# Gated two-axis Toeplitz convolution: order of stores, loads and small products changed at four joints between phases

## The chip, the cores and the metric

The kernel runs on one core of a Trainium2 chip. The metric is the time in microseconds (us) of one execution on the device; the median of three runs is taken. TensorE (PE, with its weight loads as PEld), VectorE (DVE), ScalarE (ACT) and GpSimd (POOL) compute; SyncE (SP) issues the DMAs. Each engine works through its own list of instructions in order, and they meet only at semaphores.

## The reference

x has 8 images of 64 x 64 places with 96 channels. Per place, `xn = x / (norm(x) / sqrt(96) + eps)`; `u = silu(xn @ u_w.T + u_b)` and `v = silu(xn @ v_w.T + v_b)` have 288 channels. Two small networks (three layers of 256, each preceded by the same normalising and a relu) give for every channel a row of coefficients per distance, one for the rows and one for the columns of the image:

```
out = tno(v, -3, rpe2 ...) + tno(v, -2, rpe1 ...)   # per channel, a Toeplitz product along each axis
out = u * out
return out @ o_w.T + o_b + shortcut
```

All of it is fp32; a product on PE is made of three, high and low parts of both operands (high x high, low x high, high x low).

## The kernel before, in words

The eight images are worked in two halves of four images. A half has 32 steps (`STEPS`); a step is 128 positions of each of 4 images, and 4 steps are a chunk (`CHUNKS` = 8).

**Phase A (half 0)** normalises x and projects it. POOL squares x (`square_a0`), DVE sums the squares and makes 1/norm in 14 small instructions, "pieces" (`sum_a0`, `norms_a0`, lines 698 to 720), POOL scales x (`scale_a0`, L463), PE transposes it (`transpose_x`, L1024), ACT copies out the high part xh (L570), DVE the low part xl (`low_x`, L790), PE projects it in four pairs of 6 products (`project`, L1035: two pairs for v, two for u), ACT applies silu (L574). In step t, PE transposes x of step t + 1 first. v stays in SBUF, u is stored to DRAM by SP (`store_u`, L323) from two places: u_out in odd steps, one slot of u_in in even steps. In the first chunks PE also makes the networks' products: per layer `rpe_sums` in the chunk's step 0, `rpe_spreads` (L992) in step 2, which needs DVE's r_diag (L735) at the end of that chunk's norms, and `rpe_layers` in step 3; all stand ahead of the step's projections. The start is special: two steps (`FIRST`) are loaded and normalised by themselves, DVE squares the first chunk, and PE runs 12, 34 and 8 warming transposes (`WARM`, L1067) around the first sums.

**Phase C (each half)** is the convolution, 36 units of 8 channels: SP loads the unit's runs of coefficients to a "stage" (`load_stage`, L346, two DMAs a unit), DVE spreads them out as toepA (L877) and toepB (L883), PE transposes v (L1109, evacuated by ACT to vt), multiplies along columns (L1122) and along rows (L1137); ACT brings y back into v's place. Of the last unit's y, DVE copies the crossing half (L918). During phase C of half 0, SP also loads x of half 1 chunk by chunk (`load_norms`), POOL squares it (L476) and DVE sums and normalises it (`sum_a1`, L741) between the toeplitz copies.

**Phases B** use the result: SP loads u (`load_u`, L318) into the four slots of u_in, POOL multiplies it by y ("gate", L530), PE transposes the product (L1048), ACT and DVE split it (L594 to L598, L934), PE projects it out (L1058, L1061), DVE adds the shortcut (L943). Phase B of half 0 also projects half 1's x (`body0`); phase B of half 1 does the output alone (`body1`). The four slots of u_in are also the places of the stages; the table `STAGE_PLACES` says which three serve in each half. Step 0's gate is split: the first 256 channels (`EARLY`) are gated before the last units are done, the rest after the crossing copy (`open_b`).

The order of all of it is written out by hand, per engine; the waits are counts of semaphores. The lines the change touches are in SP's list (`phase_a`, `phase_c`, `phase_b0`), POOL's opening and `open_b`, DVE's opening, its `phase_a` and `phase_c`, PE's `phase_a`, and the head of ACT's list. SP's order before, in the last chunk of phase A:

```
for r in range(CH):
    if last and r == 1:
        sp.wait_ge(a_stored, 32 * A_PARTS)
        for n in range(STAGES):
            load_stage(0, n)
    store_u(0, CH * c + r, u_tile(0, r), ua_stored[r % 2])
```

Of the kernel before, what the change touches and what calls it, by code (L numbers as in the profile page):

```python
# [33 lines left out]
D = 288  # L34
RPE, LAYERS = 256, 3
# [23 lines left out]
def tno_kernel(nc, x, x_eT, u_wT, u_b, v_wT, v_b, o_wT, o_b, pos_w, pos_b, lwT, lb, out_wT, out_b, out):  # L59
# [7 lines left out]
    with ctx:  # L67
# [65 lines left out]
        STAGE_PLACES = ((0, 1, 3), (0, 1, 2))  # L133
# [84 lines left out]
        FIRST = 2  # L218
        WARM = (12, 34, 8)
# [35 lines left out]
        def _(sp):  # L255
# [15 lines left out]
            sp.dma_start(r_pw[:, 0], pos_w).then_inc(pos_loaded, 16)  # L271
            sp.dma_start(r_pw[:, 1], pos_b).then_inc(pos_loaded, 16)
# [76 lines left out]
            def phase_a(c, first, last):  # L349
                if c + 3 < CHUNKS:  # L350
                    load_x_all(c + 3)
                for r in range(CH):
                    if last and r == 1:
                        sp.wait_ge(a_stored, 32 * A_PARTS)
                        for n in range(STAGES):
                            load_stage(0, n)
                    store_u(0, CH * c + r, u_tile(0, r), ua_stored[r % 2])
# [32 lines left out]
            def phase_b0():  # L390
# [3 lines left out]
                def body(c, first, last):  # L394
                    for r in range(CH):
# [50 lines left out]
        def _(pool):  # L446
# [52 lines left out]
            for r in range(CH):  # L499
                square_a0(1, r)  # L500

            def phase_a(c, first, last):
                for r in range(CH):
                    if not (first and r < FIRST):
# [53 lines left out]
            def body1(c, first, last):  # L558
                for r in range(CH):
                    if not (last and r == CH - 1):  # L560
# [5 lines left out]
        def _(act):  # L566
            def high_x(xs, r, bank=X_BANK):
# [118 lines left out]
        def _(dve):  # L686
# [128 lines left out]
            dve.wait_ge(x_all_loaded, 32)  # L815
            squares_of(FIRST, CH - FIRST)
# [425 lines left out]
```

## Time and profile before

| | us |
|---|---|
| three runs | 774.66, 775.45 (median), 776.88 |
| the profiled execution, its own time | 774.17 |
| its span, first to last instruction | 772.4 |
| busy: PE / PEld / DVE / ACT / POOL | 744.4 / 679.2 / 479.1 / 532.1 / 280.9 |
| mean granted clock of PE, as a share of 2.4 GHz | 0.991 |

Phase A lasts until about 154 us, the first convolution until 304, phase B of half 0 until 519, the second convolution until 669, phase B of half 1 to the end. The profile is of one execution. A row of the timeline gives the start, the duration, the engine with line and operation, result and operands, the count of merged instructions, and in brackets how long the engine had been idle before it and who released it. Ends of PE's rows are modelled: products overlap, so that a row's end can lie behind the next row's start.

### The profile page before, as it was taken

Reading aid. Unit: us, or ns where it says so; the run is one execution under the profiler, and the core shown is the slowest. Engines: PE = TensorE matmul, PEld = TensorE weight load, DVE = VectorE, ACT = ScalarE, POOL = GpSimd, SP = SyncE. Lnnn points to the kernel's source line nnn. Section 1 sums busy time; section 2 is a strip of 40 time slices with the busy share of each in tenths; the row PEclk is TensorE's granted clock in tenths of the full one; section 3 lists DMA queues with packets and bytes.
Section 4 is the critical chain, followed back from the end, with each engine's and each line's share of the span. In section 5 each row is a group of like instructions: output and inputs, shape, how many; then the busy total and the mean of one; then the engine's idle time right before and its main releaser. Section 6 shows DMA issues by size and latency. Waiting matters only on the chain.

```text
span 772.4 us, 19174 instructions
## 1 busy us (share of the span) xinstructions
PE 744.4 (96%) x7202; PEld 679.2 (88%) x7202; DVE 479.1 (62%) x860; ACT 532.1 (69%) x864; POOL 280.9 (36%) x187
## 2 busy tenths in 40 slices
PE   8999999989999998899999999998999999899998
PEld 7899899988999998799999999988999999777886
DVE  7876655248889887444444444445554455488887
ACT  3566688756676665777777777774666666566775
POOL 4333442112122114555555554420000000488985
PEclk9999999999999999999999999999999999999999
DMA  8755576698988785588888988868555556589996
GB/s 195 207 159 168 166 188 188 195 218 182 205 200 181 168 179 154 158 276 270 264 272 268 271 271 269 267 164 214 133 137 137 130 129 152 173 249 313 344 331 201
DMA packets 132308, 161.15 MB, mean 209 GB/s; under 512 B 69772, under 2 KB 97420, under 8 KB 132236
## 3 DMA queue, kind: packets, MB, share of 16 engines
q1 hardware_dynamic: 132236, 160.15, 74.5%
q8 instruction: 50, 0.82, 0.5%
q14 instruction: 22, 0.18, 0.1%
HBM read 109.49 MB, written 50.63 MB: 207 GB/s over the span
## 4 chain that ended last, share of the span: by engine, by line
PE 86%; DVE 5%; DMA 4%; ACT 1%; issue 1%; POOL 1%; SPq 1%; POOLq 0%; ACTq 0%; DVEq 0%
PE ps L1035 23%; PE ps L1137 16%; PE ps L1058 11%; PE ps L1109 10%; PE ps L1048 10%; PE ps L1122 9%; PE ps L1024 3%; PE ps L1061 2%; DMA stage<-a_dram 1%; PE ps L1067 1%; DMA u_dram<-u_out 1%; DMA u_in<-u_dram 1%; DMA u_dram<-u_in 1%; POOL u_in L530 1%; DVE r_diag L735 1%
## 5 line engine op out<-in xcount | busy, mean ns | idle before, releaser
L530 POOL TENSOR_TENSOR u_in<-u_in,v 128x1152 f32<-128x1152 f32 (+2 forms) x66 | 174.7, 2653 | 153.0 <-DMA u_in<-u_dram 138.9
L934 DVE TENSOR_TENSOR g<-ps,g 128x512 fp32r<-128x512 f32 (+1 forms) x192 | 125.5, 680 | 49.4 <-ACT g L598 42.8
L883 DVE COPY toepB<-stage 64x512 f32<-64x512 f32 x144 | 102.5, 712 | 83.2 <-PE ps L1137 70.9
L1137 PE MATMUL ps<-toepB,vt 128*128 128x128 f32 x1152 | 141.4, 276 | 0.9 <-DVE toepB L883 0.9
L1137 PEld LDWEIGHTS ps<-toepB,vt 128*128 128x128 f32 x1152 | 135.9, 194 | 1.2 <-issue 1.2
L1035 PE MATMUL ps<-wv,xh 97*128 97x288 f32 x512 | 118.1, 306 | 4.2 <-DVE xl L790 4.2
L1035 PE MATMUL ps<-wu,xh 97*128 97x288 f32 x512 | 121.1, 302 | 0.0
L790 DVE TENSOR_TENSOR xl<-ps,xh 96x512 fp32r<-96x512 f32 x64 | 43.7, 683 | 117.3 <-ACT xh L570 117.3
L574 ACT ACTIVATE v<-ps 128x576 f32<-128x576 f32 (+1 forms) x128 | 83.5, 653 | 37.2 <-PE ps L1035 28.7
L1048 PE MATMUL ps<-ident,u_in 128*128 128x128 f32 (+1 forms) x768 | 100.9, 274 | 4.7 <-POOL u_in L530 3.5
L1058 PE MATMUL ps<-g,wo 128*96 128x512 f32 x384 | 102.7, 403 | 0.0
L626 ACT COPY vt<-ps 128x1024 f32<-128x1024 f32 x72 | 72.9, 1013 | 37.9 <-PE ps L1109 37.9
L1048 PEld LDWEIGHTS ps<-ident,u_in 128*128 128x128 f32 (+1 forms) x768 | 82.9, 127 | 14.5 <-issue 2.9
L1035 PEld LDWEIGHTS ps<-wu,xh 97*128 97x128 f32 x512 | 88.6, 191 | 2.8
L574 ACT ACTIVATE u_out<-ps 128x576 f32<-128x576 f32 x96 | 62.3, 652 | 41.8 <-PE ps L1035 35.0
L1035 PEld LDWEIGHTS ps<-wv,xh 97*128 97x128 f32 x512 | 85.8, 189 | 5.6 <-issue 3.4
L1122 PE MATMUL ps<-v,toepA 64*64 64x128 f32 x2304 | 83.0, 280 | 5.9 <-DVE toepA L877 3.6
L594 ACT CAST g<-ps 128x512 fp32r<-128x512 f32 x128 | 68.9, 590 | 27.5 <-PE ps L1048 27.5
L638 ACT COPY v<-ps 64x512 f32<-64x512 f32 x140 | 81.4, 582 | 3.4
L633 ACT COPY v<-ps 128x512 f32<-128x512 f32 x72 | 42.2, 587 | 58.4 <-PE ps L1137 58.4
L1122 PEld LDWEIGHTS ps<-v,toepA 64*64 64x64 f32 x2304 | 64.9, 132 | 14.7 <-issue 3.8
L1058 PEld LDWEIGHTS ps<-g,wo 128*96 128x96 f32 x384 | 60.0, 163 | 18.6
(83 smaller groups left out, 1053.3 us busy)
## 6 DMA issues: line engine op xcount, KB each, us to landing
stage<-a_dram SPq DMA_DIRECT2D x144, 256.0 KB, 4.3
u_in<-u_dram SPq DMA_DIRECT2D x64, 576.0 KB, 5.5
u_dram<-u_out SPq DMA_DIRECT2D x48, 576.0 KB, 3.3
x_e<-in_x_eT SPq DMA_DIRECT2D x64, 192.0 KB, 4.4
out<-x_e SPq DMA_DIRECT2D x64, 192.0 KB, 4.1
u_dram<-u_in SPq DMA_DIRECT2D x16, 576.0 KB, 3.3
x_n<-in_x SPq DMA_DIRECT2D x16, 384.0 KB, 5.6
xa<-in_x SPq DMA_DIRECT2D x64, 96.0 KB, 4.7
```

Source lines behind the costliest of these rows:

```text
L530: return nc.gpsimd.tensor_tensor(out=tile, in0=tile, in1=v[:, start // 2:end // 2, bass.ds(t * NB, NB)].rearrange("p c n e -> p n c e"), o ...
L574: nc.scalar.activation(target, source, ACT.Silu).then_inc(silu_done, 1)
L626: nc.scalar.copy(vt[n % 2][:], ps[:, VT_BANK:VT_BANK + 2].rearrange("p b (c m) -> p (b c) m", m=P)).then_inc(vt_ready, 1)
L638: nc.scalar.copy(v[to, pair + pairs:pair + 2 * pairs], ps[of, bank + 1].rearrange("p (c e m) -> p c m e", e=2, m=P)).then_inc(conv_out, 1)
L883: nc.vector.tensor_copy(toepB[n % 2][rows, :, rows], stage[half][n % STAGES][rows, axis].rearrange("p k c -> p c k")[:, :, ::-1]).then_inc ...
L934: nc.vector.tensor_tensor(out=low, in0=ps[0:w, bank], in1=high.bitcast(f32), op=ALU.subtract).then_inc(gl_ready, 1)
L1035: last = nc.tensor.matmul(ps[:, bank + n % 2, 0:D], (xh, xl)[xp][r % 2][:, n * P:(n + 1) * P], w[:, wp], start=(k == 0), stop=(k == len(SP ...
L1048: last = nc.tensor.transpose(columns[:, n // 2, n % 2], u_in[:, r % CH, n, k * P:k * P + KW[k]], ident[:])
L1058: nc.tensor.matmul(ps[0:E, bank], wo[:, 2 * k + wp], tile[:, 2 * k + gp], start=(k + s == 0), stop=False)
L1109: last = nc.tensor.transpose(ps[:, VT_BANK + c // NB, (c % NB) * P:(c % NB + 1) * P], v[:, UNIT // 2 * n + c // 2, :, c % 2], (ident, swap ...
L1122: last = nc.tensor.matmul(ps[to, SET_BANK[n % 2] + b, c * P:(c + 1) * P], toepA[n % 2][of, ch], v[of, UNIT // 2 * n + ch // 2, :, ch % 2], ...
L1137: last = nc.tensor.matmul(ps[:, SET_BANK[n % 2] + c // NB, (c % NB) * P:(c % NB + 1) * P], vt[n % 2][:, c], toepB[n % 2][:, c], start=Fals ...
```

## The change

- SP, end of phase A: the store of u of a step goes ahead of the loads of runs; the third unit's runs are loaded one step later.
- ACT issues the two loads of r_pw; SP did, ahead of x.
- Opening: POOL scales steps 2 and 3 before, and between, the squares of chunk 1; DVE's second squaring waits for the first scaling; DVE sums chunk 1's squares in step 1 instead of 0 and runs its norms in step 2, behind `rpe_norm`.
- PE, phase A: the networks' products of chunks 0 to 3 stand behind the second pair of the step (`networks`, called in `phase_a`); only the second result keeps its place.
- Phase C, half 0: loads of x, sums and norms of half 1 move by one unit (`NORMS_FROM` = 4; before, sums at units 3, 7, ...; now at 4, 8, ...); the load of u into slot 2 moves from unit 4 to unit 34. `low_x` of half 1's first step stands ahead of the crossing copies.
- Half 1's stages lie in slots 1, 2, 3 instead of 0, 1, 2; u of step 0 is loaded first of the four, and the first 256 channels of both step 0 and step 1 are gated early.

```diff
-        STAGE_PLACES = ((0, 1, 3), (0, 1, 2))
+        STAGE_PLACES = ((0, 1, 3), (1, 2, 3))
...
                 for r in range(CH):
+                    store_u(0, CH * c + r, u_tile(0, r), ua_stored[r % 2])
                     if last and r == 1:
                         sp.wait_ge(a_stored, 32 * A_PARTS)
-                        for n in range(STAGES):
+                        for n in range(2):
                             load_stage(0, n)
-                    store_u(0, CH * c + r, u_tile(0, r), ua_stored[r % 2])
+                    if last and r == 2:
+                        load_stage(0, 2)
...
-                    if half == 0 and n == STAGES + 1:
+                    if half == 0 and n == NORMS_FROM + 1:
                         for k in range(2):
                             sp.wait_ge(ua_stored[k], 16 * (STEPS // 2))
+                        load_norms(0)
+                    if half == 0 and n % 4 == 0 and n > NORMS_FROM:
+                        load_norms((n - NORMS_FROM) // 4)
+                    if half == 0 and n == UNITS - 2:
                         load_u(0, 2, 2)
-                        load_norms(0)
-                    if half == 0 and n % 4 == 3 and 0 < n // 4 < CHUNKS:
-                        load_norms(n // 4)
...
                     sp.wait_ge(ub_stored, 16 * STEPS)
-                    load_u(1, 3, 3)
+                    load_u(1, 0, 0)
...
-                            for n in range(STAGES):
+                            for n in range(2):
                                 load_stage(1, n)
+                            sp.wait_ge(y_transposed, NCH * (t + 1))
+                            load_stage(1, 2)
                         store_u(1, t, u_out, ub_stored)
...
-            for r in range(CH):
-                square_a0(1, r)
+            for r in range(FIRST, CH):
+                scale_a0(r, 0, r)
+                for k in range(2 * (r - FIRST), 2 * (r - FIRST) + 2):
+                    square_a0(1, k)
...
             def open_b(half):
                 conv_through(pool, half, EARLY // UNIT - 1)
-                gate(half, 0, 0, 1, 0, EARLY).then_inc(ug_part, 1)
+                for t in range(1 + half):
+                    gate(half, t, t, 1, 0, EARLY).then_inc(ug_part, 1)
                 conv_through(pool, half, UNITS - 1)
-                pool.wait_ge(ug_part, half + 1)
-                gate(half, 0, 0, 1, EARLY, D).then_inc(ug_ready, 1)
+                for t in range(1 + half):
+                    pool.wait_ge(ug_part, half + t + 1)
+                    gate(half, t, t, 1, EARLY, D).then_inc(ug_ready, 1)
...
         def _(act):
+            act.dma_start(r_pw[:, 0], pos_w).then_inc(pos_loaded, 16)
+            act.dma_start(r_pw[:, 1], pos_b).then_inc(pos_loaded, 16)
...
             dve.wait_ge(x_all_loaded, 32)
+            dve.wait_ge(x_scaled, 1)
             squares_of(FIRST, CH - FIRST)
...
-                    if first and r == 0:
+                    if first and r == 1:
                         sum_a0(1)
...
+                    if first and r == 2:
+                        run(pieces)
...
                 if half == 0:
                     set_x_rows(0)
+                    low_x(STEPS, 0)
                 dve.wait_ge(conv_done, UNITS * (half + 1))
...
                         project(0, t, r, pair)
                         if opening and pair == 1:
                             transpose_x(t + 1, r + 1)
+                        if pair == 1:
+                            networks(c, r)
```

## Rows read from the trace of the kernel before

**Rows 1.** The page's busy line: us, share of the span, instructions.
```profile
PE 744.4 (96%) x7202; PEld 679.2 (88%) x7202; DVE 479.1 (62%) x860; ACT 532.1 (69%) x864; POOL 280.9 (36%) x187
```

**Rows 2.** Busy time by stretch, PE: length, busy, granted clock, DMA share, GB/s.
```profile
159.00:161.00 2.00, 2.00 (x12) 0.50 0.97 235
...
304.00:306.00 2.00, 0.00 (x0) 1.00 0.90 236
```

**Rows 3.** DMA issues: count, KB each, median us to landing.
```profile
free_rows<-in_x SPq DMA_DIRECT2D x4, 192.0 KB, 3.5
...
r_pw<-in_pos_b SPq DMA_DIRECT2D x1, 2.0 KB, 1.7
```

**Rows 4.** Timeline of the opening, 14 to 31 us, on four engines.
```profile
14.59 3.18 POOL L476 TENSOR_TENSOR x_sq<-free_rows 128x384 f32<-128x384 f32 x4
...
17.39 0.57 ACT L570 CAST xh<-ps 96x512 fp32r<-96x512 f32 x1
...
19.24 0.68 DVE L790 TENSOR_TENSOR xl<-ps,xh 96x512 fp32r<-96x512 f32 x1
...
19.98 0.40 PE L1035 MATMUL ps<-wv,xh 97*128 97x288 f32 x1 [1.15 <-DVE xl L790]
...
20.70 0.20 DVE L720 RECIPROCAL rn<-n_tmp 128x8 f32<-128x8 f32 x1
...
22.01 1.74 DVE L741 TENSOR_REDUCE n_tmp<-x_sq 128x16 f32<-128x1536 f32 x1
...
24.27 0.16 DVE L718 TENSOR_SCALAR n_tmp<-n_tmp 128x16 f32<-128x16 f32 x1
...
29.51 0.25 DVE L720 RECIPROCAL rn<-n_tmp 128x16 f32<-128x16 f32 x1
...
30.72 0.64 PE L1024 MATMUL ps<-ident,xa 128*96 128x128 f32 x4 [0.24 <-POOL xa L463]
```

**Rows 5.** The networks' wait: waits of PE, chain of waits, timeline of PE.
```profile
PE ps L992 <- DVE r_diag L735: 4.0, 3, 1.5
...
66.41 3.20 PE ps L1035 x24
...
84.89 0.71 PE L992 MATMUL ps<-r_diag,r_ones 128*128 128x128 f32 x4 [1.24 <-DVE r_diag L735]
```

**Rows 6.** Timeline of SP and PE at the first convolution; landing of stage loads.
```profile
144.37 4.05 SPq L346 DMA_DIRECT2D stage<-a_dram  x6
...
151.24 0.33 SPq L323 DMA_DIRECT2D u_dram<-u_in  x1
...
DMA to landing us min/median/max: 3.8/5.7/9.7
...
156.88 1.14 PE L1122 MATMUL ps<-v,toepA 64*64 64x128 f32 x32 [2.30 <-ACT u_out L574]
...
162.82 1.14 PE L1122 MATMUL ps<-v,toepA 64*64 64x128 f32 x32
...
166.84 1.14 PE L1122 MATMUL ps<-v,toepA 64*64 64x128 f32 x32
```

**Rows 7.** Timeline of PE and DVE within the first convolution.
```profile
182.06 2.02 PE L1137 MATMUL ps<-toepB,vt 128*128 128x128 f32 x16 [0.88 <-DVE toepB L883]
...
280.47 3.77 DVE L883 COPY toepB<-stage 64x512 f32<-64x512 f32 x2 [1.17 <-PE ps L1137]
```

**Rows 8.** Timeline at the start of half 1's projections.
```profile
303.96 1.41 DVE L918 COPY v<-ps 64x512 f32<-64x512 f32 x2 [2.29 <-PE ps L1137]
...
306.35 0.37 PE L1035 MATMUL ps<-wv,xh 97*128 97x288 f32 x1 [2.42 <-DVE xl L790]
...
307.48 1.45 ACT L574 ACTIVATE v<-ps 128x576 f32<-128x576 f32 x2 [2.93 <-PE ps L1035]
```

**Rows 9.** Timeline of PE at the start of the last phase.
```profile
670.93 0.60 PE L1048 MATMUL ps<-ident,u_in 128*32 128x128 f32 x4 [1.31 <-POOL u_in L530]
673.47 2.50 PE L1048 MATMUL ps<-ident,u_in 128*128 128x128 f32 x12 [1.94 <-POOL u_in L530]
```

More of the change, by code:

```diff
@@ L218, in tno_kernel @@
         FIRST = 2
+        NORMS_FROM = 4
         WARM = (12, 34, 8)
@@ L269, in load_x_all @@
                     sp.dma_start(x_chunk(c)[H * i:H * i + H], rows_of(0, CH * c, CH, i)).then_inc(x_all_loaded, 16)
-            sp.dma_start(r_pw[:, 0], pos_w).then_inc(pos_loaded, 16)
-            sp.dma_start(r_pw[:, 1], pos_b).then_inc(pos_loaded, 16)
             for first, steps, loaded in ((0, FIRST, x_first_loaded), (FIRST, CH - FIRST, x_all_loaded)):
@@ L498, in _ @@
                 split_low(n, w)
-            for r in range(CH):
-                square_a0(1, r)
+            for r in range(FIRST, CH):
+                scale_a0(r, 0, r)
+                for k in range(2 * (r - FIRST), 2 * (r - FIRST) + 2):
+                    square_a0(1, k)
             def phase_a(c, first, last):
                 for r in range(CH):
-                    if not (first and r < FIRST):
+                    if not first:
                         scale_a0(CH * c + r, c, r)
@@ L559, in body1 @@
                 for r in range(CH):
-                    if not (last and r == CH - 1):
+                    if not (last and r == CH - 1) and not (first and r == 0):
                         gate(1, CH * c + (r + 1), r + 1, c + 1 + (r + 1) // CH).then_inc(ug_ready, 1)
@@ L831, in phase_a @@
                         pieces = norms_a0(c + 1, c if networks and not first else None)
-                    if r < 2 and not last:
+                    if r < 2 and not last and not first:
                         half_way = len(pieces) // 2
-                        if first:
-                            half_way = (0, len(pieces))[r]
-                            run(pieces[0:half_way])
-                        else:
-                            run(pieces[half_way * r:half_way * (r + 1)])
+                        run(pieces[half_way * r:half_way * (r + 1)])
                     if networks and r == 2:
                         rpe_norm(c)
+                    if first and r == 2:
+                        run(pieces)
                     if networks and r == 3:
@@ L903, in phase_c @@
                         toeplitz(0, n + 2)
-                    if half == 0 and n % 4 == 3 and n // 4 < CHUNKS:
-                        sum_a1(n // 4)
-                        pieces = iter(norms_a1(n // 4))
-                    if half == 0 and n >= 3:
+                    if half == 0 and n % 4 == 0 and n >= NORMS_FROM:
+                        sum_a1((n - NORMS_FROM) // 4)
+                        pieces = iter(norms_a1((n - NORMS_FROM) // 4))
+                    if half == 0 and n >= NORMS_FROM:
                         run(itertools.islice(pieces, 4))
@@ L920, in phase_c @@
                                           ).then_inc(conv_crossed, 1)
-                if half == 0:
-                    low_x(STEPS, 0)
             def set_rows(half, tiles):
@@ L1062, in project_out, with networks @@
                                          start=False, stop=True).then_inc(o_projected, 1)
+            def networks(c, r):
+                if c <= LAYERS and r == 0 and c:
+                    rpe_sums(c)
+                if c <= LAYERS and r == 2:
+                    rpe_spreads(c)
+                if c < LAYERS and r == 3:
+                    rpe_layers(c)
+                if c == LAYERS and r == 3:
+                    rpe_result(0)
             def warm(count):
@@ L1084, in phase_a @@
                         transpose_x(t + 1, r + 1)
-                    if c <= LAYERS and r == 0 and c:
-                        rpe_sums(c)
-                    if c <= LAYERS and r == 2:
-                        rpe_spreads(c)
-                    if c < LAYERS and r == 3:
-                        rpe_layers(c)
-                    if c == LAYERS and r == 3:
-                        rpe_result(0)
                     if c == LAYERS + 1 and r == 0:
```

## The prediction

> **What bounds the kernel now.** I read the page's busy line first: TensorE is busy 96% of the span [rows 1]. So a saving has to come from an idle gap of PE, or from a stretch where its clock was lowered; another engine's time matters only where PE waits for it. Second I read the timeline of PE for rows that carry a bracket, the gap and its releaser: each part of the change aims at one of them. Third comes the granted clock by stretches: after some gaps PE ran at 1.2 GHz, half its level, for a while (four times, as behind the gap at 156.88), but after the gap before 306.35 it did not [rows 2]. Inside the long loops the chain of waits is PE alone.
>
> **Opening of phase A.** The two small loads of r_pw go from SP's queue to ScalarE's, so all of SP's loads start earlier. They land 1.7 us after issue; x's first pieces take 3.5 [rows 3]. The first product isn't set by x but by a fixed run of warming transposes behind the networks' first sums, which need r_pw: I take 0, with 0 and 1.8 us lost as ends, if r_pw, now beside x, lands as late as x does. The Trainium skill, "DMA: Bandwidth & Descriptors", section "Issuing engines are not separate DMA queues", says that DMAs of all issuing engines interleave on the same 16 DMA engines; by it the two small loads share the engines with x's first pieces, and the sum would be 1.8 us worse (a rival below). No row here has a load from ScalarE's queue.
>
> POOL now scales steps 2 and 3 before most squares of chunk 1. Before, four squares (3.18) held back VectorE's norms from 14.6 on, and xl of step 1 came at 19.24 although ScalarE's half was there at 17.96 [rows 4]. Without them xl starts at 18.0, and PE's gap of 1.15 before 19.98 is gone. What is late next is chunk 1's norms. The opening norms end at 19.7 (20.90 less 1.2). Then POOL in its order: scale 0.8, two squares 1.6, scale 0.8, two squares 1.6 (a quarter of 3.18 each): 24.5. VectorE's sum waits for the last square and takes 1.74: 26.3. Behind it in VectorE's order stand xl of step 3 (0.68) and the networks' scaling (estimate 0.7, two instructions no longer than an xl together): 27.7. Then fourteen pieces of norms: alone 3.0 (the last five of the opening took 1.06 from 19.84), beside POOL's squares 5.5 (24.27 to 29.76). The four squares of chunk 2 now start when the sum ends and run until 29.5, beside half of the pieces: 4.2, so 31.9. Scale 0.8: PE transposes x of step 4 at 32.8, where it did at 30.72: **2.1 lost** (ends: 0.9 with 3.0, 3.4 with 5.5). PE, faster so far, has nothing else from about 27.2: step 1 from 18.8, two steps of 3.65 (3.20 of products [rows 5] and, as an estimate, 0.45 of transposing), 0.45 of networks' products, and waits of 0.7 for scaled x. That makes an idle stretch of 5.6 us, more than twice those in the rows. The gap of 2.30 was followed by half clock, that of 2.42 wasn't [rows 2, 6, 8]; for so much longer a gap I take one lowered stretch, priced as the unit at 156.88: 5.94 instead of 4.02, **1.9 lost** (ends 0, and 3.8 for two). The Trainium skill, "TensorE: Matmul & The Clock Gate", section "What's actually happening", says that "the default state is throttled, and activity releases the throttle". By that the lowering is certain and 1.9 stands; by the row of 304 to 306, two idle us with full clock before and after, the sum would be 1.9 us better.
>
> **Networks' products in mid-step.** PE waited 4.0 us in three waits for r_diag [rows 5]. The spreads now stand behind 12 of a step's 24 products (3.20), 1.6 us later, with useful work ahead. But the sums move as much, and VectorE's chain of norms, which begins with them, starts later too, by something between 0 and 1.6, of which I take half, 0.8, since VectorE has xl of the next step to make meanwhile. So 1.24 - 1.6 + 0.8 leaves 0.45 a time: **2.7 won** (4.0 less three times 0.45; ends 0, if the chain moves with the sums, and 4.0). The layers and the result merely change places with products: 0; VectorE's next work (the adding, squaring, sum) comes 1.6 later but has half a step in hand. If that is gone, xl of the next chunk is late by the same 0.4 to 0.8.
>
> **Phase A to the first convolution.** SP issued six loads of runs (4.05) ahead of the store of u_out of step 29, ScalarE waited for that store, and PE 2.30 for ScalarE; then a short wait and the lowered clock made unit 0 last 5.94 (156.88 to 162.82) instead of 4.02 (to 166.84) [rows 6]. With the store first, one step of 3.6 before that of step 30 at 151.24, so at 147.6, this goes: 2.30 + 1.92 = 4.2. What is late next is the first run: SP issues its second load at about 148.6 (store 0.3, one load 0.68) instead of 145, and queued behind it are unit 1's loads, the store of step 30 and unit 2's. Landing takes 3.8 to 9.7, median 5.7: 154.3, and 0.7 for toepA (a copy of xl's size) gives 155.0 against 154.58, when PE is ready. So 0.4 stays: **3.8 won** (ends 4.2, and 2.1 lost with 9.7: 159.0 against 156.88, the clock as before).
>
> **Norms of the second half, one unit later.** PE waited 0.88 for toepB at 182.06 because the first sum stood ahead of it [rows 7]. The load of u that queued ahead of x_n goes to unit 34, and sum and load move together by one unit of 4.02: **0.8 won** (ends 0 and 0.88 here; the same spacing repeats eight times, see the rivals).
>
> **First x of the second half.** xl stood behind the crossing of the last y (303.96, 1.41), and PE waited 2.42 for it. Now it is done before the crossing starts; PE multiplies the first pair at 303.95, the second after the crossing at 305.4. ScalarE's silu needs POOL's gate of step 0's last channels, a ninth of a gate (some 2.5, rows 9) and two handovers behind the crossing, about 0.6: 306.0 instead of 307.48, and all behind follows: **1.5 won** (ends 0 and 2.42) [rows 8, 9]. The norms' last two pieces now stand ahead of it; if POOL's early gate, which moves with them to about 300.9, blocks them, it is 0.
>
> **Second convolution and last phase.** Its first run is still loaded at the same place in SP's order (two, a wait long met, one): 0, the wait stays. Gating most of step 1 early takes a full gate off POOL after the crossing: step 1 is ready 0.5 after step 0 instead of 2.5, PE's 1.94 before 673.47 goes, and with it most likely the lowered clock behind it (1.9). The 1.31 before 670.93 stays, as step 0's last channels need the crossing [rows 9]. POOL's second early gate can delay VectorE's toepB of units 34 and 35, both with over 2 us in hand. u of step 4 is loaded no earlier, so 0.3 comes back: **3.5 won** (ends 1.6 without the clock, and 3.8).
>
> **Sum.** -2.1 - 1.9 + 2.7 + 3.8 + 0.8 + 1.5 + 3.5 = 8.3 won. The profiled execution took 774.17 us (span 772.4 and 1.8 around it): 765.9. It lies 1.3 under the median of the runs, 775.45, so I forecast 775.45 - 8.3 = **767.2**.
>
> **Rivals.**
> *The opening pays.* If chunk 1's norms end about when they did (29.76), nothing of the 2.1 + 1.9 is lost: 763.2. For it: PE's gap of 1.15 does go. Against it: the sum can't start before POOL's sixth instruction, worked out above. 0.18.
> *The next waits take over.* The first run lands 7.7 after issue, between the median and the worst, so PE starts where it did (my 3.8 gone), and the lowered clock in the last phase stays (1.9): 772.9; with 9.7 another 2.1. For it: 9.7 is in the trace, and six loads with three stores share the DMA engines. Against it: fewer loads stand ahead of the first run. 0.20.
> *Chains move with what they feed.* Networks 0 and the first x 0: 4.2 less, 771.4. For it: sums and spreads move together. Against it: PE has 1.6 us of products more ahead of the wait. 0.08.
> *r_pw lands late.* The warming starts 1.8 later, and the opening's chain with it: 769.0. For it: it is now loaded beside x. Against it: 2 KB a load. 0.05.
> *Slower than before: squares over toepB.* POOL's square of x_n takes the pair of toepB copies from about 1.4 (each of xl's size) to 3.77 [rows 7], 2.4 late, now hidden in each of eight groups of four units. If the shift by one unit puts the square on the copy that PE needs next, each group pays. From (8.3 + 0.8) / 8 = 1.1 a group on the change loses; at 1.6 a group, 12.8 and the 0.8 gone, it is 780.8. Against it: load, square and sum move together, and seven of the eight groups made no gap before. 0.07.
> My forecast gets 0.42.
>
> **How the numbers follow.** No change is within 0.3% of 775.45, about what a measurement of this kernel can tell: 773.1 to 777.8. Faster: the forecast, the first, third and fourth rival, 0.73, and 0.11 of the second, 0.84. Same: 0.09 of the second. Slower: 0.07, the last. The range reaches from 1.2 under the first rival (its joints at their better ends) to just under the second's middle: 762.0 to 772.5. It leaves out half of the second rival, the slower one and 0.03 below, 0.20 in all.
>
> **What would show it.** PE's first rows: no gap at step 1, then one of 4 to 6 us before x of step 4, released by xa, with half clock behind it; if that gap is under 2 us, my opening is wrong. Gaps before the spreads of about 0.5. No wait for u_out at the first convolution, at most 1 us for toepA, full clock there. The gap before the second half's first product under 0.3, another before its second pair. Two lowered stretches in all instead of four: opening and second convolution. Wrong altogether: gaps before toepB every fourth unit.

## The result: 773.48 us, and the profile after

The changed kernel took 773.48 us (median of 22 runs, 769.71 to 776.49), the kernel before 776.15 in 22 runs beside them: ratio 0.9954, 95% interval 0.994 to 0.9968. That is 2.7 us faster by the medians and 3.6 by the ratio, where 8.3 was forecast; 767.2 and the whole range, 762.0 to 772.5, lie below the measured median. A second set of runs gave 773.41 against 776.42: 3.0 us by the medians, 3.2 by the ratio of 0.9959 (0.9934 to 0.9983).

The profiled execution of the changed kernel took 775.57 us, 2.1 more than its own median, while that of the kernel before, 774.17, lies 2.0 under its median of 22. The two profiles laid side by side would thus show a kernel that got slower. A change of 0.5% can't be read from one pair, so a second profile of the same changed kernel (771.55 us, called "second profile" below) stands beside the first.

> The changed kernel as it is, once more, to compare the others of this call with on one chip: ratio 0.9954 by its first runs (0.994 to 0.9968).

The page of the changed kernel, its busy line and its chain of waits by engine:

```profile
PE 746.2 (96%) x7202; PEld 679.4 (88%) x7202; DVE 483.2 (62%) x860; ACT 532.8 (69%) x864; POOL 280.6 (36%) x188
...
PE 79%; DMA 9%; DVE 6%; SPq 2%; POOL 2%; issue 1%; ACT 1%; DVEq 0%; POOLq 0%; ACTq 0%
```

The busy line is as it was [rows 1]; the chain was 86% PE and 4% DMA before. DMA has become a larger part of what ends late. PE's waits in the changed kernel, with total, count and longest:

```profile
PE ps L1034 <- POOL xa L467: 5.9, 1, 5.9
PE ps L1137 <- DVE toepA L888: 3.9, 2, 3.1
PE ps L1002 <- DVE r_diag L747: 2.7, 3, 0.9
PE ps L1058 <- POOL u_in L537: 2.4, 5, 1.3
...
PE ps L1152 <- POOL toepB L521: 1.8, 1, 1.8
```

The first is the idle stretch of the opening. The third is what is left of 4.0. The fourth holds four small waits that the kernel before hardly had. The last is new: TensorE waits until GpSimd has zeroed a toepB.

Where the time went: I take the start of one PE row in the changed kernel less that of the same row in the kernel before, and the difference from one landmark to the next. Gains are positive.

| up to this row (start before) | term | forecast | first profile | second profile |
|---|---|---|---|---|
| x of step 4 transposed (30.72) | opening's chain, r_pw | -2.1 | -3.4 | -2.5 |
| x of step 5 transposed (36.19) | clock behind it | -1.9 | -2.6 | -2.1 |
| first transposes of v (153.48) | networks in mid-step | +2.7 | +1.3 | +1.4 |
| unit 4's toepA products (174.87) | stores ahead of the runs | +3.8 | -0.1 | +1.4 |
| unit 35's toepA products (300.42) | norms one unit later | +0.8 | +1.1 | +1.2 |
| x of step 34 transposed (316.01) | first x of the second half | +1.5 | +1.5 | +1.7 |
| unit 1 of the second convolution (529.17) | its start | 0 | -0.7 | 0.0 |
| transposes of step 2, last phase (678.08) | two steps gated early | +3.5 | +3.8 | +3.8 |
| last product (768.55) | rest of the last phase | 0 | -2.3 | -2.0 |
| sum | | +8.3 | -1.4 | +2.7 |

Four terms fell short: the opening, the networks, the first convolution and the rest of the last phase. The experiments take them in turn.

### The profile page after: what moved, and what is told of

It reads as the page before. It is cut to its first block, busy times and chain, and to the rows that moved or that the text cites. A ratio compares the mean times of both kernels' runs of the same rounds, so it can differ in the third digit from the quotient of the medians.

```text
span 773.8 us, 19177 instructions
## 1 busy us (share of the span) xinstructions
PE 746.2 (96%) x7202; PEld 679.4 (88%) x7202; DVE 483.2 (62%) x860; ACT 532.8 (69%) x864; POOL 280.6 (36%) x188
## 4 chain that ended last, share of the span: by engine, by line
PE 79%; DMA 9%; DVE 6%; SPq 2%; POOL 2%; issue 1%; ACT 1%; DVEq 0%; POOLq 0%; ACTq 0%
PE ps L1045 22%; PE ps L1152 16%; PE ps L1124 10%; PE ps L1137 10%; PE ps L1068 7%; PE ps L1058 7%; PE ps L1034 3%; DMA u_in<-u_dram 3%; DMA x_e<-in_x_eT 2%; DMA free_rows<-in_x 2%; PE ps L1071 1%; POOL u_in L537 1%; DMA u_dram<-u_out 1%; DVE x_e L953 1%; DVE n_tmp L715 1%
## 5 line engine op out<-in xcount | busy, mean ns | idle before, releaser
L894 DVE COPY toepB<-stage 64x512 f32<-64x512 f32 x144 | 107.2, 745 | 81.8 <-PE ps L1152 73.2
L1045 PE MATMUL ps<-wv,xl 97*128 97x288 f32 x256 | 76.1, 297 | 0.0
```

Source lines behind the costliest of these rows:

```text
L894: nc.vector.tensor_copy(toepB[n % 2][rows, :, rows], stage[half][n % STAGES][rows, axis].rearrange("p k c -> p c k")[:, :, ::-1]).then_inc ...
L1045: last = nc.tensor.matmul(ps[:, bank + n % 2, 0:D], (xh, xl)[xp][r % 2][:, n * P:(n + 1) * P], w[:, wp], start=(k == 0), stop=(k == len(SP ...
```

## The experiments

Each was timed in five rounds beside the kernel before on the same chip; I compare ratios. The changed kernel is 0.9954 and 0.9959; 0.001 is 0.8 us.

**The opening.** The changed kernel, timeline of the opening on four engines (start, us, engine and line, operation, and in brackets the idle time before and its releaser):

```profile
15.89 0.37 PE L1045 MATMUL ps<-wv,xh 97*128 97x288 f32 x1 [0.61 <-DVE xl L802]
...
25.43 1.75 DVE L753 TENSOR_REDUCE n_tmp<-x_sq 128x16 f32<-128x1536 f32 x1 [1.92 <-POOL x_sq L480]
...
27.33 3.18 POOL L480 TENSOR_TENSOR x_sq<-free_rows 128x384 f32<-128x384 f32 x4 [1.93 <-DMA free_rows<-in_x]
...
29.00 0.75 DVE L710 TENSOR_SCALAR n_tmp<-n_tmp 128x16 int32<-128x16 int32 x1
...
30.86 0.17 DVE L714 SCALAR_TENSOR_TENSOR n_tmp<-n_tmp 128x16 f32<-128x16 f32 x1
...
33.23 1.61 POOL L467 TENSOR_TENSOR xa<-free_rows,rn 128x384 f32<-128x384 f32 x2 [2.73 <-DVE rn L732]
34.12 1.09 PE L1034 MATMUL ps<-ident,xa 128*96 128x128 f32 x4 [5.92 <-POOL xa L467]
```

The idle stretch was forecast as 5.6 and is 5.92. Its chain is the forecast one: VectorE's sum (25.43 instead of 24.5, as r_pw and all behind it came 0.9 late here; 24.54 in the second profile), the pieces of norms until 33.15 (4.8 instead of 4.2), GpSimd's scaling. The window behind it, 34 to 40 us (its length, busy time and instructions of PE, PEld, DVE, ACT and POOL, granted clock, DMA share, GB/s):

```profile
34.00:40.00 6.00, 5.88 (x27) 5.86 (x28) 0.69 (x1) 1.89 (x3) 0.85 (x2) 0.51 0.13 51
```

0.51 is the lower level, 1.2 GHz, after 5.92 us without work. *Opening as before* (with VectorE's sum and norms of chunk 1 one step earlier again, and r_pw on SyncE's queue):

```diff
-            for r in range(FIRST, CH):
-                scale_a0(r, 0, r)
-                for k in range(2 * (r - FIRST), 2 * (r - FIRST) + 2):
-                    square_a0(1, k)
+            for r in range(CH):
+                square_a0(1, r)
...
-                    if not first:
+                    if not (first and r < FIRST):
                         scale_a0(CH * c + r, c, r)
```

> The changed kernel with its opening as before: r_pw loaded first on SyncE's queue, all four squares of chunk 1 ahead of the scaling of steps 2 and 3, VectorE's sum and norms of chunk 1 one step earlier. Theory A (the opening of the change costs what the two profiles show at the transposes of x of step 5: 0.9 for r_pw, 2.5 for chunk 1's norms, 2.6 for half clock): 6.0 us faster than the changed kernel, ratio to the kernel before 0.988. Rival B (what is lost there is mostly made good later, since the joint of phase A and the first convolution waits for stores that come whenever they come): ratio 0.994 to 0.996, as the changed kernel. Rival C (the lowered clock comes and goes from one execution to the next and belongs to no part): 3.4 faster, ratio 0.991.

Measured: 770.28 us, 0.9891 (0.9872 to 0.991), 4.9 us faster than the changed kernel. Theory A's 6.0 is nearest; C's 3.4 (0.991) is the end of the interval. Its timeline of PE: a gap of 2.10 ahead of x of step 3, 0.21 ahead of step 4.

```profile
26.17 0.64 PE L1032 MATMUL ps<-ident,xa 128*96 128x128 f32 x4 [2.10 <-POOL xa L469]
...
30.67 0.64 PE L1032 MATMUL ps<-ident,xa 128*96 128x128 f32 x4 [0.21 <-POOL xa L469]
```

And its window from 34 to 40 us, at full clock:

```profile
34.00:40.00 6.00, 6.00 (x52) 5.99 (x50) 4.07 (x7) 4.03 (x8) 0.00 (x0) 1.00 0.30 123
```

*Is it the idling that lowers the clock?* 36 transposes of the identity fill most of the stretch:

```diff
+                        if first and r == CH - 1:
+                            wait(pe, xl_ready, t + 1)
+                            for _ in range(36):
+                                nc.tensor.transpose(ps[:, X_BANK, 0:P], ident[:], ident[:])
                         transpose_x(t + 1, r + 1)
```

> The changed kernel with 36 more transposes of the identity on TensorE ahead of the transposes of x of step 4, in the idle stretch of 5.9 us at 28 to 34 us (about 4.9 us of them); nothing waits for them. Theory A (TensorE's idling is what the half clock behind it follows, 6.8 us of it in the profile): x of step 4 is no earlier, but the half clock goes, 3.4 us: ratio 0.991. Rival B (the lowered clock comes whatever TensorE does, or only moves): 0.995 to 0.996.

Its row for x of step 4, x of step 5 in the changed kernel and then in this one, and this one's window behind the stretch:

```profile
34.16 0.64 PE L1034 MATMUL ps<-ident,xa 128*96 128x128 f32 x4 [2.02 <-POOL xa L467]
```

```profile
42.22 0.60 PE L1034 MATMUL ps<-ident,xa 128*96 128x128 f32 x4
```

```profile
39.63 0.60 PE L1034 MATMUL ps<-ident,xa 128*96 128x128 f32 x4
```

```profile
34.00:40.00 6.00, 5.84 (x49) 5.84 (x49) 2.37 (x6) 2.65 (x5) 0.89 (x2) 1.00 0.17 67
```

x of step 4 comes at the same time (34.16 for 34.12) and the clock stays full; x of step 5 is transposed at 39.63 instead of 42.22. From x of step 4 to x of step 5 it is 5.47 here, as in the kernel before, and 7.6 to 8.4 in all nine profiles that have the stretch unfilled. So the idling is what the half clock followed, and it cost 2.6 here (2.1 to 2.9 over the nine). The runs gave 772.34 us, 0.9946 (0.9922 to 0.997): 0.6 us by the ratio, 1.1 by the medians. The expected 3.4 lies outside that interval, and rival B's 0.995 to 0.996 inside it: what the stretch costs at the end of the kernel the runs don't settle. The Trainium skill, "TensorE: Matmul & The Clock Gate", section "What's actually happening", says that the throttled state is the default and activity releases it: these two stretches agree (a granted clock of 0.51 behind the idle one, 1.00 behind the filled one).

*r_pw alone.* The two loads back at the head of SyncE's queue in the changed kernel, and, the other way round, moved to ScalarE's queue in the combined kernel (below), where SyncE has them:

```diff
-            act.dma_start(r_pw[:, 0], pos_w).then_inc(pos_loaded, 16)
-            act.dma_start(r_pw[:, 1], pos_b).then_inc(pos_loaded, 16)
...
+            sp.dma_start(r_pw[:, 0], pos_w).then_inc(pos_loaded, 16)
+            sp.dma_start(r_pw[:, 1], pos_b).then_inc(pos_loaded, 16)
```

> The changed kernel with the two loads of r_pw back at the head of SyncE's queue, all else as changed. Theory A: the first product comes 0.9 earlier (14.97 again) and everything behind it too: ratio 0.994 to 0.9945. Rival B: the pieces of x, now 1.4 later in the queue, hold back chunk 1's norms by as much as r_pw gains, so x of step 4 is transposed no earlier: ratio 0.9954 as the changed kernel.

> e10_combined with the two loads of r_pw on ScalarE's queue, as the change has them. Theory A (r_pw lands 0.9 later and the opening with it): 0.5 to 0.9 slower than e10_combined. Rival B (the warming transposes absorb it, and x a little earlier makes up for the rest): within 0.3 of it, or up to 0.9 faster, since the squares of chunk 1 no longer wait for x.

The first gave 773.28 us, 0.9927 (0.9906 to 0.9948): 2.1 better with SyncE's queue. The second gave 762.80, 0.9801 (0.9769 to 0.9833), beside 763.15 and 0.9792 of its control: no difference. The intervals overlap in both. In the profile of the changed kernel r_pw's second half landed 2.8 after issue instead of 1.7 [rows 3], and the networks' sums came at 5.95 instead of 5.04. The first product came at 14.35 to 16.37 in ten profiles with ScalarE's queue (median 15.30), at 14.64 to 15.45 in eight with SyncE's (14.95). Between the sums and the first product PE runs the 34 warming transposes. They took 6.30 us before; in the first and the second profile of the changed kernel they were:

```profile
7.65 6.32 PE L1088 MATMUL ps<-ident 128*128 128x128 f32 x34
```

```profile
7.72 5.33 PE L1088 MATMUL ps<-ident 128*128 128x128 f32 x34
```

The same 34 took 3.91 to 6.79 over all eighteen profiles. In the second profile the sums came 0.98 later than before and the first product only 0.02 (14.99 against 14.97). So the price of this part stays open: 0.35 by these medians, 0 to 2 by the runs. The Trainium skill, "DMA: Bandwidth & Descriptors", section "Issuing engines are not separate DMA queues", states that loads issued by another engine share the DMA engines with the rest; the later landing (2.8 instead of 1.7) agrees with it.

**The networks.** PE still waits 0.9 three times. Only the sums go back to the head of their step:

```diff
+                    if c <= LAYERS and r == 0 and c:
+                        rpe_sums(c)
                     for pair in range(PAIRS):
...
             def networks(c, r):
-                if c <= LAYERS and r == 0 and c:
-                    rpe_sums(c)
```

> The changed kernel with the networks' sums back at the head of their step, while the spreads stay behind 12 of the 24 products. Theory A (the waits of 0.9 for r_diag are left because VectorE's chain starts with the sums and moved almost as far as the spreads): the three waits go, 2.7 us faster than the changed kernel, ratio about 0.992. Rival B (the chain is held by VectorE's other work, xl of the next step first of all, and not by the sums): waits of 0.5 or more stay, less than 1.2 us faster, ratio 0.994 to 0.9955.

Measured: 769.61 us, 0.9917 (0.9886 to 0.9948), 3.3 us faster than the changed kernel beside it (0.9959). The same spreads, first in the changed kernel, then in this one:

```profile
53.53 0.71 PE L1002 MATMUL ps<-r_diag,r_ones 128*128 128x128 f32 x4 [0.94 <-DVE r_diag L747]
```

```profile
51.66 0.71 PE L1002 MATMUL ps<-r_diag,r_ones 128*128 128x128 f32 x4
```

The bracket is gone, at all three places. Theory A holds: VectorE's chain starts with the sums, and moving both moved the chain as well.

**The first convolution.** The changed kernel, timeline of SyncE, GpSimd and PE:

```profile
152.68 2.77 SPq L345 DMA_DIRECT2D stage<-a_dram  x4
155.93 0.33 SPq L322 DMA_DIRECT2D u_dram<-u_in  x1
156.30 1.48 SPq L345 DMA_DIRECT2D stage<-a_dram  x2
159.10 0.33 SPq L322 DMA_DIRECT2D u_dram<-u_out  x1
...
160.06 1.15 PE L1137 MATMUL ps<-v,toepA 64*64 64x128 f32 x32 [0.79 <-DVE toepA L888]
...
166.35 1.82 POOL L521 MEMSET toepB<- 64x512 f32 x2 [6.86 <-DMA u_dram<-u_out]
...
168.23 2.55 PE L1152 MATMUL ps<-toepB,vt 128*128 128x128 f32 x16 [1.85 <-POOL toepB L521]
170.71 1.99 PE L1137 MATMUL ps<-v,toepA 64*64 64x128 f32 x32
```

The forecast step is there: no wait for u_out, 0.79 for toepA (0.4 forecast). But the second toepB lies where u_out lay, so GpSimd zeroes it, and VectorE fills it (166.26), only when the store of step 31 has landed. The kernel before:

```profile
157.40 0.32 SPq L323 DMA_DIRECT2D u_dram<-u_out  x1
...
160.65 1.84 POOL L514 MEMSET toepB<- 64x512 f32 x2 [5.61 <-DMA u_dram<-u_out]
```

In the changed kernel that store was issued at 159.10 (157.40 before), behind the six loads of runs that used to lie ahead of the last three stores, and GpSimd began 7.2 after that (3.2 before). PE waits 1.85, and the next products run at the lower level (1.99 instead of 1.14 us). *Unit 2's runs behind that store*:

```diff
-                    if last and r == 2:
+                    if last and r == 3:
                         load_stage(0, 2)
```

> The changed kernel with the loads of the runs of unit 2 moved behind the store of u of step 31, which then stands ahead of them in the queue. Theory A (the zeroing of the second toepB waits for that store, which lands late behind six loads of runs): the wait of 1.85 at 168.23 and the half clock behind it (1.9) go, the store lands 1.5 to 3 earlier: 3 to 3.8 us faster than the changed kernel, ratio 0.991. Rival B: the runs of unit 2 land too late instead, PE waits for the third toepA by as much: ratio 0.995 to 0.997.

Measured: 770.91 us, 0.9903 (0.9886 to 0.9921), 4.0 us faster. Its timeline:

```profile
159.40 0.33 SPq L322 DMA_DIRECT2D u_dram<-u_out  x1
159.76 10.48 SPq L345 DMA_DIRECT2D stage<-a_dram  x8
...
165.09 1.89 POOL L521 MEMSET toepB<- 64x512 f32 x2 [5.31 <-DMA u_dram<-u_out]
...
167.03 2.05 PE L1152 MATMUL ps<-toepB,vt 128*128 128x128 f32 x16 [0.28 <-POOL toepB L521]
169.01 1.14 PE L1137 MATMUL ps<-v,toepA 64*64 64x128 f32 x32
```

Issued 0.3 later than in the changed kernel, the store releases GpSimd 5.7 after issue instead of 7.2; the wait is 0.28 and the next products take 1.14. Two loads fewer ahead of one store were worth about the whole forecast term.

*Both mends together*:

> The changed kernel with its opening as before (and r_pw back at the head of SyncE's queue) and the loads of the runs of unit 2 behind the store of step 31: the edits of e1_opening_back and e3_unit2_last together. Theory A (two separate losses): their gains add, 0.9891 and 0.9903 against 0.9954 of the changed kernel make 0.984. Rival B (both meet in the same wait at the first convolution, so that one gain takes part of the other's): 0.987 to 0.989.

Measured: 766.98 us, 0.9877 (0.9845 to 0.9909), in B's range by ratio, with A's 0.984 just outside the interval. By medians it is 6.4 faster than the changed kernel, where the two gains alone make 8.9: part of them overlaps, or the chips differ; this isn't settled. In its profile the wait for toepA at the second convolution is 4.36 instead of 3.08 and 3.69, which takes 0.7 to 1.3 back.

**The last phase.** *Its start as before, in the changed kernel* (one early gate, with the places of runs and u that go with it):

```diff
-                for t in range(1 + half):
-                    gate(half, t, t, 1, 0, EARLY).then_inc(ug_part, 1)
+                gate(half, 0, 0, 1, 0, EARLY).then_inc(ug_part, 1)
...
-                    if not (last and r == CH - 1) and not (first and r == 0):
+                    if not (last and r == CH - 1):
                         gate(1, CH * c + (r + 1), r + 1, c + 1 + (r + 1) // CH).then_inc(ug_ready, 1)
```

> The changed kernel with the last phase as before: one step gated early instead of two, the runs and u in the old places. Theory A (the DMA engines are at 1.02 to 1.04 of their time from 700 us on in both kernels, so what PE gains at the start of the last phase it loses again to u that lands late): only 0 to 1.5 slower than the changed kernel, ratio 0.9955 to 0.9975. Rival B (the forecast's 3.5 for this part holds and the loss behind 700 belongs to something else): 3.5 slower, ratio 1.000.

Measured: 776.37 us, 0.9982 (0.9966 to 0.9998): 2.2 us slower, above A's 1.5 and under B's 3.5. In the profile the wait was back (1.93; 1.94 before [rows 9]), without half clock behind it. From the gap of 1.31 to the last product this kernel took 96.1 us; eleven profiles with two early gates took 93.8 to 96.2 (median 95.4), two with one gate and half clock 97.6 (the kernel before) and 98.6 (the last run below).

By the profiles, then, at full clock only 0.7 of the 1.93 is left at the last product (96.1 against the median of 95.4), and the rest is lost again behind 700 us; the runs' 2.2 don't show that loss. Busy time from 700 to 745 us by PE, PEld, DVE, ACT and POOL, then granted clock, DMA share and GB/s, in the kernel before and the changed one:

```profile
700.00:745.00 45.00, 44.95 (x292) 36.05 (x291) 39.80 (x63) 32.24 (x62) 41.90 (x16) 1.00 1.03 333
```

```profile
700.00:745.00 45.00, 44.48 (x284) 34.72 (x283) 38.27 (x60) 31.17 (x60) 40.26 (x16) 1.00 1.02 322
```

Two rows of PE in that window of the changed kernel:

```profile
701.13 1.52 PE L1058 MATMUL ps<-ident,u_in 128*128 128x128 f32 x12 [0.24 <-POOL u_in L537]
...
740.12 1.52 PE L1058 MATMUL ps<-ident,u_in 128*128 128x128 f32 x12 [0.24 <-POOL u_in L537]
```

Both kernels have the DMA engines busy all the time there. Is that what takes the gain? *Thin x loads (less DMA; 6 of the 96 partitions, so that part of the output lacks the right x), and one more store a step (more; `wide` is a view of v, `extra` a new semaphore)*:

```diff
-                            load_xe(1, t, r)
+                            sp.dma_start(x_e1[0:6, r].rearrange("e (s m) -> e s m", s=2), tokens_of(x_eT, 1, t)[0:6]
+                                         ).then_inc(xe_loaded[1][r], 16)
```

```diff
                             load_xe(1, t, r)
+                            sp.dma_start(u_dram[0, bass.ds(t, 1)].rearrange("s p m -> p (s m)")[:, 0:384],
+                                         wide[:, t]).then_inc(extra, 16)
```

> The changed kernel with the x that the last phase adds to its outputs loaded only in part from step 4 on: 6 of 96 partitions, 12 KB instead of 192 KB a step, so that a step moves 780 KB instead of 960 (part of the output is not computed from the right x). Theory A (from 700 us on the DMA engines set the pace, at 1.02 of their time): the gaps behind 700 go (1.1) and the steps of the last phase, 3.09 us each, come near the 2.95 of its first steps: 2 to 4 us faster than the changed kernel, ratio 0.990 to 0.993. Rival B (TensorE sets the pace, the gaps are chance): 0.9945 to 0.9955.

> The same thin x loads with the last phase's start as before (one step gated early). Theory A (without the DMA's limit the early second gate is worth the 1.94 of its wait, and 1.9 more where half clock would follow it): 1.9 to 3.8 slower than e6_thin_x. Rival B (the DMA engines have no part in it): as far behind e6_thin_x as e4_last_back was behind the changed kernel, 1 to 2 us.

> The changed kernel with one more store of 192 KB in each of the last 28 steps of the last phase, from v to a part of u's memory that nothing reads any more: 1152 KB a step instead of 960. Theory A (the DMA engines set the pace behind 700 us): a step takes a fifth longer, some 3.5 us instead of 3.09: 10 to 17 us slower than the changed kernel, ratio 1.008 to 1.017. Rival B (TensorE sets the pace and the transfers have room): 0 to 2 us slower, ratio 0.995 to 0.998.

The same window with thin loads and with the additional store, and then three starts of a step with the latter:

```profile
700.00:745.00 45.00, 45.00 (x292) 36.24 (x291) 40.42 (x62) 32.44 (x63) 41.49 (x17) 1.00 0.90 276
```

```profile
700.00:745.00 45.00, 41.33 (x251) 30.05 (x250) 34.26 (x55) 27.81 (x54) 36.15 (x14) 1.00 1.03 350
```

```profile
714.27 1.53 PE L1064 MATMUL ps<-ident,u_in 128*128 128x128 f32 x12 [0.29 <-POOL u_in L543]
717.77 1.53 PE L1064 MATMUL ps<-ident,u_in 128*128 128x128 f32 x12 [0.35 <-POOL u_in L543]
721.29 1.53 PE L1064 MATMUL ps<-ident,u_in 128*128 128x128 f32 x12 [0.37 <-POOL u_in L543]
```

Less load: PE has no gap, and the phase takes 93.2 from the gap of 1.31, and 95.3 with one gate: in these profiles the second early gate is worth its wait of 1.94 and a little more, and nothing is lost again. More load: steps of 3.5 instead of 2.95, and 780.63 us, 1.0053 (1.0036 to 1.007), 7.2 slower than the changed kernel beside it. A's 3.5 a step came, its 10 to 17 not, since the first steps are loaded ahead and the last ones have no loads behind them: about half of the 28 were slowed. In time the thin loads gave 772.92 us, 0.9951 (0.9934 to 0.9968), no gain over the changed kernel, and 775.49, 0.9986 (0.9967 to 1.0005), with one gate, 2.6 slower, in A's range. But one gate cost 2.2 without thin loads too, so this doesn't tell A from B. For the thin loads the profiles say 2.2 and the medians nothing. The runs with thin loads had a granted clock of 0.986 to 0.990, those of the changed kernel 0.986 to 0.993; with span times (1 - clock) as what the clock took, that is 10.2 us on average instead of 8.2, about the difference. In the profile with thin loads the lowered stretches lie ahead of the last phase, which the loads can't touch. But the same sum gives 5.3 for the kernel with the filled stretch, 3 less than the changed kernel, of which its runs showed 0.6 to 1.1. So it is no proof: that the DMA engines take part of the gain stands in the profiles alone. And they don't always take it: of the eleven, the kernel with the sums early (93.8) and the combined kernel below (93.9) lost hardly anything, at a DMA share of 1.03.

**A combined kernel.** The opening as before, unit 2's runs late, the sums early, and one edit more, the second convolution's first runs ahead of the store of step 30:

```diff
-                            for n in range(2):
-                                load_stage(1, n)
+                            load_stage(1, 1)
...
+                        if t == STEPS - 2:
+                            sp.wait_ge(y_transposed, NCH * t)
+                            load_stage(1, 0)
                         store_u(1, t, u_out, ub_stored)
```

> The edits of e5_both and e9_sums_early together, and the loads of the second convolution's first runs one step earlier in SyncE's order, ahead of the store of u of step 30 (their place in the buffer of u is free from step 29's transposes on). Theory A (each wait is a separate loss): from e5_both's 0.9877 on, 2.7 less for the networks, 3 to 4.4 for the wait of 4.36 for toepA at the second convolution, and 1.7 for the half clock behind it: 7 to 9 us, ratio 0.976 to 0.979. Rival B (the waits only move to the next joint): 0.983 to 0.988.

Measured: 761.13 us, 0.9806 (0.9776 to 0.9837), and in a second set of runs 763.15, 0.9792 (0.9756 to 0.9829): 2% faster than the kernel before, and 12.3 us faster than the changed kernel beside the first. That lies between A (0.976 to 0.979) and B (0.983 to 0.988), at A's end. What kept it from more, in PE's waits of its first profile:

```profile
PE ps L1034 <- POOL xa L471: 5.4, 2, 2.8
...
PE ps L1152 <- POOL toepB L523: 1.5, 2, 1.3
```

The wait of 3 to 4.4 for toepA at the second convolution is gone; one of 1.3 for the zeroed toepB stands behind it, as at the first. On this kernel the two questions on the last phase once more (thin loads; one early gate, with the changed places kept), beside it as control:

> The kernel of e10_combined once more, to compare the others of this call with: ratio 0.9806 by its first runs (0.9776 to 0.9837).

> e10_combined with the thin x loads of e6_thin_x (12 KB instead of 192 in each of the last 28 steps; part of the output is not computed from the right x). Theory A (DMA load lengthens the last phase): 2 to 2.5 faster than e10_combined, as the last phase was in the profiles (93.2 from the gap of 1.31 on instead of 95.0 to 96.2). Rival B (the profile's difference was chance): within 0.7.

> e10_combined with one step gated early instead of two (the places of the runs and of u as changed). Theory A (most of the 1.94 won at the start goes again to loads that come late): 0.5 to 1.5 slower than e10_combined, up to 1.9 more if half clock follows the wait. Rival B (the forecast's term): 3.5 slower.

Thin loads: 762.47 us, 0.9787 (0.9758 to 0.9817), 0.7 from the control, B's bound; its last phase took 93.2 again, that of the control 94.5, and of the first run of the combined kernel 93.9. The stage is 0.7 to 3.0 shorter with thin loads in every profile, but the medians of the whole kernel don't show it, and rival B isn't excluded. One gate: 765.23, 0.9827 (0.9793 to 0.986), 2.1 slower by the medians and 2.7 by the ratios, between A's 1.5 and B's 3.5; half clock followed its wait of 1.94, which A allowed for.

## Why the prediction was wrong, step by step

The direction was right, the size wrong by 4.7 to 5.6 us: 2.7 to 3.6 instead of 8.3. The step that failed most is the first convolution's 3.8, which left out who waits for the last store; undoing that alone gave 4.0. Then the chain of the networks' norms moved by more than half, and the opening and the last phase were each about 1 off in size by the runs that undid them.

- **What bounds the kernel.** That gaps of PE decide was right. What I left out is that the DMA engines can set the pace in the last phase, as they did with the additional store. The page of the kernel before showed 9 tenths and 313 to 344 GB/s in slices 37 to 39 of 40; I read DMA for landing times only.
- **r_pw: 0.** Its sums came 0.9 later, half of the 1.8 of the end and of the rival; the warming transposes behind them vary by more than that, so what it costs at the end stays open.
- **Opening: 4.0 lost.** The mechanism was right (sum behind the sixth instruction of GpSimd, gap of 5.6, then half clock). The size was 4.6 to 6.0 in the profiles, 4.9 by the run that undid it, r_pw included. VectorE's first pieces took 0.61 to 0.75 each beside GpSimd's squares and 0.17 to 0.25 after them.
- **Networks: 2.7 won.** 1.3 came. The failed step is "of which I take half, 0.8": 0.9 stayed each time instead of 0.45, so the chain moved by about 1.2 of the 1.6. With the sums left where they were, the waits are gone.
- **First convolution: 3.8 won.** This term failed most: -0.1 and 1.4. The sentence "what is late next is the first run" was answered only for unit 0. I named unit 1's loads, the store of step 30 and unit 2's loads as queued behind it, not the store of step 31, and not who waits for that: GpSimd's zeroing of the second toepB. The row of before that shows the pair is the memset at 160.65. With the 3.2 from issue to zeroing that it shows, and its 1.8 of zeroing, GpSimd would have been done at 164.2 in the changed kernel, where PE needs the tile at 166.4: what I left out is the six loads ahead of the store, which made the 3.2 into 7.2.
- **Norms, first x of the second half: 0.8 and 1.5.** 1.1 and 1.2, a little over its end of 0.88; 1.5 and 1.7. Right. The gap before the first product was 0.41 and 0.16 (under 0.3 was forecast), and the second pair starts at 309.29, right behind the crossing copy, which ends at 309.19, as forecast.
- **Second convolution: 0.** The wait of 3.08 (3.69) stayed for 3.65; the unit behind it, 6.73 and 5.31 instead of 5.38, made the difference between the two profiles.
- **Last phase: 3.5 won.** 3.8 at its start. Then "so 0.3 comes back" failed: 2.0 to 2.3 did in the two profiles. Undone, the part costs 2.1 to 2.7 us by the runs. Whether the missing 0.8 to 1.4 went to loads that come late, or to the lowered clock, which I took as won and which followed the wait in only two of four profiles with one gate, stays open.

Of the rivals "the next waits take over", 772.9, came nearest, in its number and its kind. Its place was not the first run: that was late by 0.79 only. "The opening pays" fell at the gap of 5.92; "chains move with what they feed" was half true for the networks and not for the first x. "Squares over toepB" didn't occur: no gap before toepB every fourth unit. Its sum was wrong too: with the 0.8 lost as well, the change loses from (8.3 - 0.8) / 8 = 0.9 a group on, not from 1.1. Of the signs, "two lowered stretches in all" missed: the first profile has three, behind the waits at 34, 168 and 525 us.

## What to carry to other kernels

When stores and loads of one queue change places, list for every transfer behind the moved ones who waits for its landing, not only the one that was late: here a memset two engines away waited for the last store. When two operations with a chain between them are moved together, the chain moves too; leave the one that starts it where it is. And before counting a gain at the start of a stretch, read the DMA share of the rest of it: where that is 1.0 already, the head start may be spent on transfers that come no sooner.

## What the runs showed that I had not expected

- **The same wait can be followed by full or by half clock.** Before the second convolution PE waited 3.08 in the first profile of the changed kernel, 3.69 in the second and 3.32 in the kernel with unit 2's runs late; unit 0 then lasted 6.73, 5.31 and 4.01 us. A wait of 1.71 before the second toepB was followed by a granted clock of 1.00 from 170 to 172 us in the second profile, one of 1.85 by 0.50 in the first. A price for the clock is thus a range, 0 to 2.7 behind these waits; I had taken one lowered stretch as certain or absent. The first and the last of the three waits before the second convolution, each with the start of the next unit:

```profile
525.31 1.99 PE L1137 MATMUL ps<-v,toepA 64*64 64x128 f32 x32 [3.08 <-DVE toepA L888]
...
532.04 1.14 PE L1137 MATMUL ps<-v,toepA 64*64 64x128 f32 x32
```

```profile
522.79 1.14 PE L1137 MATMUL ps<-v,toepA 64*64 64x128 f32 x32 [3.32 <-DVE toepA L888]
...
526.80 1.14 PE L1137 MATMUL ps<-v,toepA 64*64 64x128 f32 x32
```

- **A full DMA share is no fixed rate.** 1.02 went with 322 GB/s, 1.03 with 333 and 350. What told the load apart was the time to landing of u from 700 to 750 us: 5.2 with thin loads, 5.8 before, 6.2 in the changed kernel, 6.8 with the additional store.
